# A decoder of six stages: new order and fewer passes in the quantised feed-forward, later value products and three-pass outputs in the two short attentions

## The diff under test

In bm the bias no longer is added by VectorE. TensorE starts each bank of the h product with a matmul of a diagonal matrix (the token's scale over the weights' scale, 128x128, fp32) by the bias row, and the product is added to that. Gelu reads the bank itself, and scales by `hscale`. The clips are gone: a value that was scaled to at most 127 needs none, so VectorE's two halves write `q2` straight and ScalarE's two passes fall out. The order is new in all lists: the copies of the transposes (`heads_back`) and `output` come a batch later, gelu(b+1) stands between ScalarE's two passes over u, and TensorE's batch is transposes of q1, bias, transposes of q2, h product, y product.

In the short attentions the V products stand behind the first two steps of scores, and VectorE's copies of V behind the first maxima. `output` is in three passes: `wo` is split at the start (its load goes to `w_raw[0]` behind `w_ready`), and `oT` by ScalarE (high) and VectorE (low).

```diff
-        wo = st.sb("wo", [P, KD, D])
+        wo = split("wo", [P, KD, D])
+            sp.wait_ge(w_ready, 1)
+            sp.dma_start(w_raw[0][:, :, :], w_out_t.rearrange("(k p) n -> p k n", p=P)).then_inc(wo_in, 16)
...
                 def heads_out(j):
-                    dve.wait_ge(av_done, g * QUADS + (j + 1) * E)
-                    dve.tensor_copy(oT[:, :, j * P:(j + 1) * P],
-                                    obank[:, :].rearrange("p (c q) -> p c q", c=C)).then_inc(o_copied, 1)
+                    cols = slice(j * P, (j + 1) * P)
+                    dve.wait_ge(o_high, g * GB + (j + 1))
+                    dve.tensor_tensor(oT[1][:, :, cols], obank[:, :].rearrange("p (c q) -> p c q", c=C),
+                                      oT[0][:, :, cols].bitcast(F32), ALU.subtract).then_inc(o_copied, 1)
...
+            act.wait_ge(wo_in, 16)
+            act.copy(wo[0][:, :, :], w_raw[0][:, :, :]).then_inc(wo_high, 1)
...
+                def heads_out(j):
+                    act.wait_ge(av_done, g * QUADS + (j + 1) * E)
+                    act.copy(oT[0][:, :, j * P:(j + 1) * P],
+                             obank[:, :].rearrange("p (c q) -> p c q", c=C)).then_inc(o_high, 1)
...
-                for j in range(GB):
+                def value_product(j):
...
-                    for k in range(KD):
-                        ins = pe.matmul(ybank[:, :], oT[:, k, j * P:(j + 1) * P], wo[:, k, :], start=k == 0, stop=k == KD - 1)
+                    pairs = [pair for k in range(KD) for pair in parts(cut(oT, ALL, k, slice(j * P, (j + 1) * P)), cut(wo, ALL, k, ALL))]
+                    for i, (a, b) in enumerate(pairs):
+                        ins = pe.matmul(ybank[:, :], a, b, start=i == 0, stop=i == len(pairs) - 1)
...
                 for p in range(LOOK):
                     score(p)
+                for j in range(GB):
+                    value_product(j)
```

bm, VectorE (`scales` loses its product with `wout`, which becomes `hscale` and `yscale`):

```diff
-            def round_front():
-                ch.link(scales(scal1, 0))
+            def round_front(n=None):
+                ch.link(scales(scal1))
                 ch.link(dve.tensor_scalar(xn[:, :], xn[:, :], scal1[:, 2:3], ROUND, ALU.mult, ALU.add))
-                ch.link(dve.tensor_scalar(xn[:, :], xn[:, :], ROUND + 127, ROUND - 128, ALU.min, ALU.max))
+                if n is not None:
+                    dve.wait_ge(h_done, n * HB)
                 dve.tensor_scalar(q1[:, :], xn[:, :], -ROUND, None, ALU.add).then_inc(q1_ready, 1)
-            def front_out(n):
...
+                dve.tensor_scalar(diag[:, :], ident[:, :], scal1[:, 2:3], winv[:, 0:1], ALU.mult, ALU.mult).then_inc(diag_ready, 1)
+            def front_scale(n=None):
+                if n is not None:
+                    dve.wait_ge(gelu_done, n * HB)
+                dve.tensor_scalar(hscale[:, :], scal1[:, 0:1], wout[:, 0:1], None, ALU.mult).then_inc(hscale_ready, 1)
...
                 for half in HALVES:
-                    dve.tensor_scalar(u[:, half], u[:, half], ROUND + 127, ROUND - 128, ALU.min, ALU.max).then_inc(clipped, 1)
+                    dve.tensor_scalar(q2[:, half], u[:, half], -ROUND, None, ALU.add).then_inc(q2_ready, 1)
...
                 if not first:
-                    output(b - 1)
+                    heads_back(b - 1)
                 back_magnitude(b)
-                if left:
-                    front_out(b + 1)
+                if ahead:
+                    second_norm(norm + 3)
+                    round_front(b + 2)
                 back_round(b)
                 if ahead:
-                    second_norm(norm + 3)
-                dve.wait_ge(t2_done, 2 * b + 1)
-                dve.tensor_copy(q2T[:, 0:KF // 2, :].rearrange("p k n -> p (k n)"), t2_bank[0][:, :]).then_inc(t2_copied, 1)
+                    front_scale(b + 2)
+                if not first:
+                    output(b - 1)
+                    dve.wait_ge(y_ready, b + 1)
+                ch.link(dve.tensor_scalar(yscale[:, :], scal2[:, 0:1], wout[:, 1:2], None, ALU.mult))
```

bm, ScalarE and TensorE:

```diff
+                    act.activation(h[:, i * D:(i + 1) * D], h_bank[i][:, :], ACT.Gelu, scale=hscale[:, :]).then_inc(gelu_done, 1)
...
                 act.activation(u[:, :], h[:, :], ACT.Identity, bias=shift[:, :], scale=g_rstd[:, :]).then_inc(u_ready, 1)
+                if not first:
+                    heads_back(b - 1)
+                if left:
+                    gelu(b + 1)
                 act.wait_ge(scale2_ready, b + 1)
                 act.activation(u[:, :], u[:, :], ACT.Identity, bias=round_c[:, :], scale=scal2[:, 2:3]).then_inc(t_ready, 1)
-                if left:
-                    gelu(b + 1, range(HB // 2))
-                for i, half in enumerate(HALVES):
-                    act.wait_ge(clipped, 2 * b + (i + 1))
-                    act.activation(q2[:, half], u[:, half], ACT.Identity, bias=minus_round[:, :]).then_inc(q2_ready, 1)
...
+            def front_bias(n, first=False):
+                pe.wait_ge(diag_ready, n + 1)
+                if not first:
+                    pe.wait_ge(gelu_done, n * HB)
+                for i in range(HB):
+                    pe.matmul(h_bank[i][:, :], diag[:, :], b1_bc[:, i * D:(i + 1) * D], start=True, stop=False)
...
             def batch(b, left):
+                if left >= 2:
+                    front_transposed(b + 2)
+                    front_bias(b + 2)
                 pe.wait_ge(t2_copied, b + 1)
...
+                if left >= 2:
+                    front(b + 2)
```

More of the change, by code:

```diff
@@ L423, in group @@
                 row_max(1)
-                for p in range(-1, STEPS + 3):
+                if E == 1:
+                    invert_sums(0)
+                    row_max(2)
+                    row_max(3)
+                    invert_sums(1)
+                    for j in range(GB):
+                        value_out(j)
+                else:
+                    value_out(0)
+                    invert_sums(0)
+                    value_out(1)
+                    row_max(2)
+                    invert_sums(1)
+                    value_out(2)
+                    row_max(3)
+                    value_out(3)
+                for p in range(STEPS + 3):
                     if 2 * p + 2 < U:
@@ L1084, in bit_mlp @@
     ROUND = 1.5 * 2 ** 23
-    LINKS = 19
+    LINKS = 17
     with Stage(nc, "bm") as st:
@@ L1107, in bit_mlp @@
         scal2 = st.sb("scal2", [P, 4])
+        hscale = st.sb("hscale", [P, 1])
+        yscale = st.sb("yscale", [P, 1])
+        diag = st.sb("diag", [P, P])
         x = st.sb("x", [P, D])
@@ L1369, in q1T_out, with gelu, heads_back, batch @@
                 act.copy(q1T[:, :, :].rearrange("p k n -> p (k n)"), t1_bank[:, 0:D]).then_inc(t1_copied, 1)
-            def gelu(n, banks=range(HB)):
-                for i in banks:
-                    act.wait_ge(h_ready, n * HB + (i + 1))
-                    cols = slice(i * D, (i + 1) * D)
-                    act.activation(h[:, cols], h[:, cols], ACT.Gelu).then_inc(gelu_done, 1)
+            def gelu(n, first=False):
+                act.wait_ge(hscale_ready, n + 1)
+                if not first:
+                    act.wait_ge(u_ready, n)
+                for i in range(HB):
+                    act.wait_ge(h_done, n * HB + (i + 1))
+                    act.activation(h[:, i * D:(i + 1) * D], h_bank[i][:, :], ACT.Gelu, scale=hscale[:, :]).then_inc(gelu_done, 1)
+            def heads_back(b):
+                act.wait_ge(t2_done, 2 * b + 2)
+                act.copy(q2T[:, KF // 2:KF, :].rearrange("p k n -> p (k n)"), t2_bank[1][:, :]).then_inc(t2_copied_a, 1)
             q1T_out(0)
             round_weights(1, w2f)
-            gelu(0)
+            gelu(0, True)
             q1T_out(1)
-            def batch(b, left):
+            def batch(b, left, first=False):
                 act.wait_ge(shift_ready, b + 1)
@@ L1411, in _, with front_transposed @@
                 pe.matmul(y_bank[:, i:i + 1], ones[:, :], absum[:, i:i + 1], start=True, stop=True).then_inc(w_total, 1)
-            def front(n, first=False):
+            def front_transposed(n, first=False):
                 pe.wait_ge(q1_ready, n + 1)
@@ L1425, in front @@
                         ins = pe.matmul(h_bank[i][:, :], q1T[:, k, :], w1q[:, k, i * D:(i + 1) * D],
-                                        start=k == 0, stop=k == KD - 1)
+                                        start=False, stop=k == KD - 1)
                     ins.then_inc(h_done, 1)
-            pe.wait_ge(w_ready, 1)
-            front(0, first=True)
-            front(1)
+            pe.wait_ge(b_in, 32)
+            for n in range(2):
+                front_transposed(n, n == 0)
+                front_bias(n, n == 0)
+                if n == 0:
+                    pe.wait_ge(w_ready, 1)
+                front(n)
             def batch(b, left):
+                if left >= 2:
+                    front_transposed(b + 2)
+                    front_bias(b + 2)
                 pe.wait_ge(t2_copied, b + 1)
@@ L1449, in batch @@
```

(2 more changed lines are left out.)

73 lines of the change are left out of this document (40 added, 33 removed).

## The computation

```
x = x + _L0_attn_ref(_layernorm(x), w_project, w_out)          # 16 heads of 32, causal
x = x + _L0_xattn_ref(_layernorm(x), ctx, ...)                 # attends along the model axis
x = x + _L0_ffn_ref(_layernorm(x), w1, b1, w2, b2)             # quantised, below
x = x + _L1_attn_ref(_layernorm(x), ...)                       # 16 heads of 128, causal
x = x + _L1_xattn_ref(_layernorm(x), ctx, ctx, ...)            # 32 heads of 16, 8 groups for K and V
x = x + _L1_ffn_ref(_layernorm(x), lut, gate_idx, ...)         # weights from a table of 16
```

## The kernel as it stood

| | us |
|---|---|
| median of three runs (3519.82 to 3524.64) | 3522.46 |
| the profiled execution | 3514.29 |
| its span | 3512.6 |
| sa, from 0 to 339.0 | 339.0 |
| bm, from 1310.4 to 1697.8 | 387.4 |
| gq, from 2712.6 to 3088.9 | 376.3 |

### Its profile

The page is one execution under the profiler, slowest core; times in us unless marked ns, Lnnn a source line. Parts: engine busy times, 40 slices in busy tenths (PEclk is TensorE's granted clock), DMA queues, the critical chain, the costliest instruction groups (busy, mean ns, idle before and its releaser), DMA issues. The chain is left out here.

```text
span 3512.6 us, 54030 instructions
## 1 busy us (share of the span) xinstructions
PE 3053.9 (87%) x17588; PEld 2180.8 (62%) x17588; DVE 2154.8 (61%) x4131; ACT 1753.1 (50%) x4717; POOL 1559.1 (44%) x1101
## 2 busy tenths in 40 slices
PE   8997999999999972565699899898996999969999
PEld 6675555555555541222477677777875777747777
DVE  4443777777777756888477677767675555542221
ACT  4333666666666645545445445354443666631111
POOL 2222555555555540111278678677786444400000
PEclk9998999999999995777899999999998899989999
DMA  2111000000000002111322322322323111030000
GB/s 85 36 60 40 7 24 12 24 12 24 12 24 12 18 37 99 45 36 39 123 91 79 119 85 84 130 72 96 109 85 98 62 49 49 26 145 36 36 24 13
DMA packets 76071, 198.16 MB, mean 56 GB/s; under 512 B 5792, under 2 KB 7328, under 8 KB 72736
## 3 DMA queue, kind: packets, MB, share of 16 engines
q1 hardware_dynamic: 75936, 196.27, 16.3%
HBM read 162.56 MB, written 33.69 MB: 56 GB/s over the span
## 5 line engine op out<-in xcount | busy, mean ns | idle before, releaser
L1629 POOL TENSOR_TENSOR sb_terms<-sb_terms 128x1040 f32<-128x1040 f32 (+2 forms) x160 | 615.9, 3849 | 257.0 <-DVE sb_terms L1712 249.5
L776 POOL TENSOR_TENSOR ma_probs<-ma_probs,ma_rsum 128x512 f32<-128x512 f32 x512 | 523.7, 1042 | 400.1 <-DVE ma_rsum L796 398.2
L790 DVE TENSOR_REDUCE ma_negmax<-ma_scores 128x1 f32<-128x512 f32 x512 | 343.0, 676 | 136.4 <-PE ma_scores L985 136.0
L886 ACT ACTIVATE ma_probs<-ma_scores,ma_negmax 128x512 f32<-128x512 f32 x512 | 360.2, 704 | 47.8 <-DVE ma_negmax L790 47.7
L1712 DVE TENSOR_SCALAR sb_terms<-sb_idx,sb_table 128x520 f32<-128x520 int32 x512 | 352.4, 758 | 45.6 <-DMA sb_idx<-in_tm_indices 45.6
L995 PE MATMUL ma_work<-ma_ident,ma_probs 128*128 128x128 f32 x2048 | 271.0, 276 | 23.1 <-POOL ma_probs L776 18.0
L995 PEld LDWEIGHTS ma_work<-ma_ident,ma_probs 128*128 128x128 f32 x2048 | 233.6, 141 | 81.7 <-ACT ma_probsT L915 39.2
L1006 PE MATMUL ma_obank<-ma_probsT,ma_v 128*64 128x512 f32 x1024 | 233.8, 598 | 1.5 <-DVE ma_oT_low L815 1.5
L1910 PE MATMUL sb_ring<-sb_xnT_high,sb_w_high 128*128 128x512 f32 x512 | 210.9, 412 | 26.9 <-DVE sb_w_low L1669 25.3
L1910 PE MATMUL sb_ring<-sb_xnT_low,sb_w_high 128*128 128x512 f32 x512 | 206.3, 403 | 0.0
L1910 PE MATMUL sb_ring<-sb_xnT_high,sb_w_low 128*128 128x512 f32 x512 | 205.8, 402 | 0.0
(11 more groups left out here) (364 smaller groups left out, 7744.9 us busy)
## 6 DMA issues: line engine op xcount, KB each, us to landing
sb_w_raw<-in_sb_packs SPq DMA_DIRECT2D x66, 768.0 KB, 4.7
sb_wv_raw<-in_sb_w_quads SPq DMA_DIRECT2D x16, 1024.0 KB, 6.9
sb_idx<-in_tm_indices SPq DMA_DIRECT2D x32, 260.0 KB, 5.2
looked_up<-sb_found SPq DMA_DIRECT2D x32, 260.0 KB, 5.0
tm_row_low<-looked_up SPq DMA_DIRECT2D x5, 1040.0 KB, 12.2
sa_x<-in_x SPq DMA_DIRECT2D x4, 1024.0 KB, 9.3
sa_xres<-in_x SPq DMA_DIRECT2D x4, 1024.0 KB, 7.6
stream<-sa_y SPq DMA_DIRECT2D x4, 1024.0 KB, 5.3
```

The source lines that it names most:

```text
L776: pool.tensor_tensor(probs[:, r, :], probs[:, r, :], rsum[:, r:r + 1].broadcast_to([P, D]), ALU.mult).then_inc(probs_ready, 1)
L790: dve.tensor_reduce(negmax[:, u % KEPT:u % KEPT + 1], scores[u % RING][:, :], AX.X, ALU.max, negate=True).then_inc(negmax_ready, 1)
L886: act.activation(probs[:, r, :], scores[u % RING][:, :], ACT.Exp, bias=negmax[:, r:r + 1], accum_out=sums[:, r:r + 1]).then_inc(exps_ready, 1)
L1629: pool.tensor_tensor(out, left, right, ALU.add).then_inc(sums_made, 1)
```

## Expected

The prediction took bm as a ring through VectorE's turn, sa and gq as TensorE's with waits for exponentials. 3514.29 less 44 (bm), 21 (sa) and 23 (gq) is 3426; 8.2 to the median gives 3434 us, range 3408 to 3470.

## Timing with the edit

Run time went down by 3.0%.

The changed kernel takes 3415.89 us (median of four runs, 3413.62 to 3418.13), the kernel before 3523.55 us in the four runs beside it (3519.82 to 3525.88): a ratio of 0.9695, 95% interval 0.9679 to 0.9712. That is 108 us quicker; the forecast was 89 (3434 us, range 3408 to 3470). The profiled execution of after takes 3416.05 us, 0.2 us from its median; that of before is 9 us under its median. From trace to trace 98.2 us have gone.

A forecast was written before the change was run, and what follows sets the result against it.

The forecast's parts named there:

- the rival at 3418: bm: POOL's bias addition isn't late, turns of 15.2 to 15.6 us, 15 us more gained; chance 0.14.
- if nothing is waited for: bm: VectorE's turn without waits, 18.07 less 3.6 removed plus 0.7 added, is 15.2 us.
- 0.1 for the wait on its own output: bm: allowance for VectorE's wait on its own output, within the 0.7 us for diag, hscale and yscale.
- what is late next: bm: POOL's bias addition, behind the load of xres, delays g_rstd and adds 1.05 us to the turn.
- 44 us in bm: bm: total gain, with 42 us from 15 intervals shortened from 19.39 to 16.6 us.
- The bias at 3.5 us a batch, hidden by VectorE: bm: four added fp32 matmuls take 3.5 us on TensorE, whose 13.3 us a batch stay under 16.6.
- The spare time: bm: TensorE has 1.9 us to spare between the end of h and the next y product.
- granted clock in bm above 0.85: bm: sign that would show the forecast right, a granted TensorE clock above 0.85, against 0.71 before.
- The rivals with half clock: bm: bias at half clock, 18.2 us a batch, 3458, chance 0.16; TensorE at half clock throughout, 3533, chance 0.03.
- The later load of `wo`: sa: the wo weights arrive later and their copy delays the Q copies by 0 to 3 us, taken as 1.
- per group the hole (3.17) goes: gq: TensorE's 3.17 us wait for the exponentials vanishes in each group, part of 6 us a group net.
- the rival that sa would begin to pay: sa: its longer loop body makes two loop turns wait, 6 us, 3440; chance 0.05.

The follow-up runs named there:

- addition_later: Changed kernel with POOL adding the bias to xres(b-1) behind the three norms of batch b instead of ahead of them; 3417.3 us, ratio 0.9711.
- bias_twice: Changed kernel with each of the four bias matmuls of a batch done twice into its bank, result the same; 3420.4 us, ratio 0.9719.
- feed_forward_only: Changed kernel with all edits of the short attentions undone, the quantised feed-forward staying as changed; 3456.8 us, ratio 0.9826.
- before_shifted: Kernel before with 12 unread transposes added to TensorE's program behind bm's last y product, ahead of gq; 3513.7 us, ratio 0.9985.
- bias_on_vector: Changed kernel with the bias taken back from TensorE to VectorE, diagonal and bias matmuls gone; 3451.0 us, ratio 0.9809.
- shorter_shifted: Changed kernel with x loaded first, POOL's addition behind the norms, two small VectorE savings and 24 unread transposes ahead of gq; 3399.3 us, ratio 0.9657.

## Afterwards

### Why the prediction was right, and where it was off

**The sum.** 3434 us were forecast and 3416 measured, but misses of both signs make it up. From trace to trace 98 us went where the prediction had 88: 13 more in bm, 5 more in gq, 2 less in sa, and 5 given back by stages whose code is the same. The median gained 9 more, because the prediction left the new kernel's profiled execution 8 us under its median, where it isn't. By the time alone the result lies nearest to the rival at 3418; its turn of 15.2 to 15.6 us and its addition in time aren't in the trace.

**bm, the turn.** 16.6 us were forecast and 16.43 measured, by a sum of which two steps missed, one up and one down, so that the closeness is in part luck. The 15.2 us "if nothing is waited for" are too short: with both late things gone the turn is 15.56. `f_rstd`, for which VectorE waits 0.36 us in it, isn't the reason, for the turn of the earlier trace rows has the same wait inside its 18.07 us:

```profile
1500.35 0.55 DVE L1248 TENSOR_SCALAR bm_xn<-bm_x,bm_f_moments,bm_f_rstd 128x512 f32<-128x512 f32 x1 [0.36 <-POOL bm_f_rstd L1188]
```

The term that was too small is "0.1 for the wait on its own output": VectorE waits 0.41 us for yscale ahead of the next statistics. The second step is "what is late next": POOL's addition is only half of it. The step took every instruction that the moved `output` releases on POOL, but of SP's list only the load of `xres`; the load of `x` stands behind it in that list, and ends last. The delays are 0.87 us together, where 1.05 + 0.3 were forecast. `addition_later` shows what the miss costs: whoever had mended the loop by the prediction would have gained nothing.

**bm, the ends.** "44 us in bm" was too small; it was 57.4. The full turns brought about 38 of it. The first interval is 14.09 us, for batch 0 has no `output` and no `heads_back` ahead of it, and the last two are 15.87 and 15.10: with the full turns that makes 48.5. The start gave 3.8 and the tail, from the last u on, 5.1 (17.9 us against 23.0), where the prediction gave the two ends some 2 us together. The tail runs without cover: two passes of ScalarE less, and the last y product at full clock in 3.61 us where before it took 5.47.

**TensorE in bm.** The bias at 3.5 us a batch, hidden by VectorE, held (3.70; `bias_twice`). The spare time was more than the 1.9 us forecast: another 3.7 us a batch went in at no cost to the turn. The sign "granted clock in bm above 0.85" just missed, with 0.84. The rivals with half clock fell in their price, not wholly in their mechanism: the bias and h, which they needed slow, ran at full clock in every turn but the first (whose bias took 5.93 us), but eleven of the y products began at half clock, behind holes of about 3 us, and that cost nothing, as VectorE sets the turn. That is the swing that the prediction took from the Trainium skill's TensorE: Matmul & The Clock Gate, A second HAM failure mode: psum-queue depth-cycling; the traces agree that it happens here, and not that the time then lies at 3458 or above.

**sa.** 21 forecast, 18.6 measured. A group is 4.99 us shorter (from Q to Q, 79.06 before, 74.07 after) where 5.6 were forecast: 0.50 of the hole stays, K costs 0.97 and not 0.85, an output gives 0.56 and not 0.63. That is 0.9 us, more than the 0.6 that are missing, so another term was too low; it wasn't parted. The third group is only 3.8 us shorter. The later load of `wo`, put at 1 us, shows no cost: the first Q product starts at 18.07 where it started at 17.99.

**gq.** 23 forecast and 27.7 measured, but not for the reasons given. 10.4 of it come with the old loop's idle turns: the same gq code is that much quicker in `feed_forward_only`, and 10.1 in `before_shifted`. The change to the attention is worth 17.5 us there (365.9 to 348.4), or 21.1 with no idle turn on either side (344.8 in `bias_on_vector`, whose first Q products ran at a granted clock of 1.00 where after's had 0.73). Within it "per group the hole (3.17) goes" missed: of 12.7 us of waits 4.0 went. The clock made up for it. Granted 0.90 over 376.3 us and 0.96 over 348.6, TensorE lost some 38 and 14 us to it (0.10 of the one time, 0.04 of the other), so 24 came back, some 5 of them from behind the idle turns, where the sum had 16.

The prediction had the idle row before it and kept it as a cost for sa alone; the rival that sa would begin to pay fell, its turns showing no such wait, and the effect came in gq with the other sign. By the Trainium skill's Runtime: NRT & Kernel Launch, Instruction fetch mechanics, a taken branch whose target isn't in the window of instructions held must wait until it is fetched. The traces agree: the same loop waits 2.97 us at one place, with instruction packets, and not at all 12 matmuls further on, without them; and between 92 and 220 us, where two of sa's turns lie, after has no packet on that queue.

**Given back.** sb, with the same code, took 1014.7 us before and in `before_shifted` (1014.6), and 1018.8 to 1021.4 in every run with the new bm: 4 us that the prediction hadn't. In its first 100 us the granted clock is 0.89 in after, where it was 0.91; the cause wasn't tried. Why before's profiled execution lies under its median is open too.

### What to carry to other kernels

When a store or a result is moved to the end of a turn, walk the whole list of the queue behind it: every load that stands there moves too, and the last one to land sets the turn. Two late things in a row need both edits; either alone shows little or nothing, and that is no proof that it wasn't late. A stage whose code isn't touched can still change its time, so compare it before a gain is credited to an edit; the count of instruction packets told the two cases of gq apart in every trace here.

### What was not expected of the hardware

A hardware loop of TensorE stood idle at its turns, or not, by its place in the program. The old gq loop lost 2.67 and 2.97 us at its two turns in one place and nothing 12 matmuls further back. The new one lost 2.3 to 2.5 us in all in most runs at its place (1.8 and 1.9 in two), 0 when it stood 12 matmuls earlier (`bias_on_vector`), 1.3 when 12 or 24 later (`bias_twice`, `shorter_shifted`). Every trace with idle turns has 18 or 19 instruction packets of 16 KB more on TensorE's queue than every trace without. Which places spare the load wasn't worked out. And a busier TensorE had a higher granted clock (0.97 against 0.90 in `bias_twice`) with not a microsecond gained, since another engine set the turn.
